# Transposes of the attention weights on array quarters, in the scores' banks, with image statistics in quarters

**Profiler page.** How to read it: one execution, slowest core, us unless ns; L and a number is a source line. 1 busy time by engine, 2 the same in 40 slices (tenths; PEclk the granted TensorE clock), 3 DMA queues, 4 the chain that set the end, 5 groups by cost and what they waited for, 6 DMA issues and landing times.

```text
span 2340.3 us, 172213 instructions
## 1 busy us (share of the span) xinstructions
PE 2192.8 (94%) x73735; PEld 1744.1 (75%) x73735; DVE 1977.9 (85%) x4342; ACT 1886.7 (81%) x3077; POOL 1661.7 (71%) x1546
## 2 busy tenths in 40 slices
PE   0399999999999999999999999999999999999998
PEld 0278777777778777777877887778877788777886
DVE  8878898888988889888898888888888888877666
ACT  0388878888788887788878888888878888788886
POOL 1367777777677776677767777777767777777775
PEclk9999999999999999999999999999999999999999
DMA  9657777677677776677767777677777777455552
GB/s 346 263 210 285 284 267 278 260 288 288 254 282 275 284 285 260 257 289 288 284 252 282 285 283 286 260 262 285 283 268 278 270 284 285 179 193 192 192 191 111
DMA packets 110782, 611.30 MB, mean 261 GB/s; under 512 B 13088, under 2 KB 13408, under 8 KB 110688
## 3 DMA queue, kind: packets, MB, share of 16 engines
q1 hardware_dynamic: 110688, 610.42, 69.7%
HBM read 404.85 MB, written 205.52 MB: 261 GB/s over the span
## 4 chain that ended last, share of the span: by engine, by line
PE 84%; issue 8%; POOL 4%; DVE 3%; ACT 1%; SPq 0%; DVEq 0%; POOLq 0%; ACTq 0%; DMA 0%
PE qk_ps L679 23%; PE v_ps L679 15%; PE y_ps L765 13%; PE pt_ps L687 12%; PE qk_ps L749 11%; PE sc_ps L731 10%; POOL xl L279 2%; DVE moments L376 1%; POOL xh L285 1%; POOL pnorm L292 0%; DVE stats L474 0%; ACT qk L597 0%; ACT prob L601 0%; DVE os L427 0%; ACT ot L624 0%
## 5 line engine op out<-in xcount | busy, mean ns | idle before, releaser
L292 POOL TENSOR_TENSOR pnorm<-prob,rinv 128x392 f32<-128x392 f32 x512 | 432.2, 844 | 588.7 <-DVE rinv L416 588.7
L279 POOL TENSOR_TENSOR xl<-xn,xh 128x784 f16<-128x784 f32 x512 | 835.8, 1632 | 0.6
L427 DVE SCALAR_TENSOR_TENSOR os<-y_ps,bias,xs 128x392 f32<-128x392 f32 x1024 | 628.5, 614 | 12.4 <-PE y_ps L765 9.7
L365 DVE BATCH_NORM_STATS2 stats<-st 128x392 f32 (+1 forms) x992 | 543.5, 557 | 4.0 <-DMA st<-x_dram 3.7
L588 ACT ACTIVATE xn<-xs,gn 128x784 f32<-128x784 f32 x428 | 466.6, 1091 | 63.1 <-issue 63.1
L624 ACT ACTIVATE ot<-qk_ps 128x392 f32<-128x392 f32 x512 | 271.0, 529 | 289.9 <-PE qk_ps L749 289.9
L285 POOL CAST xh<-xn 128x784 f16<-128x784 f32 x512 | 438.9, 857 | 78.8 <-ACT xn L588 78.8
L397 DVE TENSOR_REDUCE smax<-sc_ps 128x8 f32<-128x392 f32 x512 | 289.1, 565 | 207.6 <-PE sc_ps L731 193.8
L765 PE MATMUL y_ps<-ot,woT 64*64 64x196 f32 x8192 | 461.6, 334 | 2.6 <-DVE os L427 1.8
L597 ACT ACTIVATE qk<-qk_ps 128x784 f32<-128x784 f32 x512 | 421.5, 823 | 34.1 <-PE qk_ps L679 19.2
L679 PE MATMUL v_ps<-w_hi,xl 128*64 128x64 f16 x8192 | 444.2, 196 | 0.0
(11 more groups left out here) (78 smaller groups left out, 3150.2 us busy)
## 6 DMA issues: line engine op xcount, KB each, us to landing
xs<-x_dram SPq DMA_DIRECT2D x256, 784.0 KB, 5.4
out_dram<-os SPq DMA_DIRECT2D x256, 784.0 KB, 3.7
st<-x_dram SPq DMA_DIRECT2D x248, 784.0 KB, 6.7
id_sb<-ident_dram SPq DMA_DIRECT2D x1, 64.0 KB, 4.0
wo_sb<-wo_dram SPq DMA_DIRECT2D x2, 32.0 KB, 3.5
wq_sb<-wq_dram SPq DMA_DIRECT2D x1, 32.0 KB, 5.4
wk_sb<-wk_dram SPq DMA_DIRECT2D x1, 32.0 KB, 5.0
wv_sb<-wv_dram SPq DMA_DIRECT2D x1, 32.0 KB, 4.5
```

The source lines that it names most:

```text
L279: nc.gpsimd.tensor_tensor(slots(xl[j], w), windows(xn[j], w), slots(xh[j], w), ALU.subtract).then_inc(xl_ready, 1)
L292: nc.gpsimd.tensor_tensor(pnorm[n % 2][:, :, 0:TOK], prob[n % 2][:, :, :], rinv[n % 2][:, :].unsqueeze(2).to_broadcast([P, PAIRS, TOK]), A ...
L365: ins = nc.vector.bn_stats(stats[:, strip, c, :], st[slot][:, c * QCOL:(c + 1) * QCOL])
L427: nc.vector.scalar_tensor_tensor(po, y_ps[h][:, 0:QCOL].rearrange("p (i c) -> p i c", i=WIN), bias[:, :], px, ALU.add, ALU.add).then_inc(y ...
```

**Timings so far.**

| | before |
|---|---|
| time, median of 3 runs (lowest to highest) | 2342.38 us (2341.56 to 2343.14) |
| profiled execution: its time, its span | 2342.14 us, 2340.3 us |
| busy: PE, DVE, ACT, POOL | 2192.8, 1977.9, 1886.7, 1661.7 us |
| PE weight loads busy | 1744.1 us |
| mean granted TensorE clock | 0.989 |
| chain of waits: PE, issue, POOL, DVE | 84%, 8%, 4%, 3% of the span |
| PE's longest waits | 69.9 us for POOL xl L279 (once, in the fill), 28.0 us for ACT qk L597, 17.8 us issue ahead of the scores |

**Task.**

```python
def reference(x, wq, wk, wv, wo, bn_gamma, bn_beta, bn_mean, bn_var):    # x: 8 x 128 x 224 x 224, f32
    def _conv1x1(t, w):
        return jnp.einsum('bchw,oc->bohw', t, w)
    def _gn(v, G=32, eps=1e-5):
        B_, C_, H_, W_ = v.shape
        g = v.reshape(B_, G, C_ // G, H_, W_)
        m = jnp.mean(g, axis=(2, 3, 4), keepdims=True)
        s = jnp.var(g, axis=(2, 3, 4), keepdims=True)
        return ((g - m) / jnp.sqrt(s + eps)).reshape(v.shape)
    ...
    Q = _conv1x1(xp, wq)      # xp is _gn(x); wq, wk, wv: 64 x 128
    K = _conv1x1(xp, wk)
    V = _conv1x1(xp, wv)
    scale = mid ** (-0.5)     # mid = 64
    def to_win(t):            # windows of 7 x 7 pixels
        t = t.reshape(B, mid, nH, win, nW, win)
        return t.transpose(0, 2, 4, 3, 5, 1).reshape(B * nH * nW, win * win, mid)
    Qw, Kw, Vw = (to_win(Q), to_win(K), to_win(V))
    attn = jax.nn.softmax(jnp.einsum('nqc,nkc->nqk', Qw, Kw) * scale, axis=-1)
    ow = jnp.einsum('nqk,nkc->nqc', attn, Vw)
    ...
    y = _conv1x1(ow, wo)      # wo: 128 x 64
    inv = bn_gamma / jnp.sqrt(bn_var + BN_EPS)
    return x + y * inv[None, :, None, None] + (bn_beta - bn_mean * inv)[None, :, None, None]
```

**Patch.** The transposes become sixteen f32 products of 49 x 49 against a part of the identity, each on a quarter of the array (64 rows by 64 columns). They write into sc_ps, the two banks of the scores, in place of pt_ps. So they wait until the subtraction of the next octet has read its scores, and the scores of the octet after that wait until ScalarE has copied the transposed weights out. VectorE's step is reordered: the subtraction follows the maximum at once, one bn_stats stands behind it and the other at the end of the step, and the inverse follows the sum. The statistics of an image are aggregated in four parts, each behind the subtraction in the first step of a group, and the last group combines the four means and variances; its chain advances at every second place. A bank named tp_ps remains for one small transposition in the set-up.

```diff
@@ -101,7 +101,10 @@
         smax = sb("smax", [P, PAIRS])
         ssum = sb("ssum", [P, PAIRS])
         rinv = [sb(f"rinv{j}", [P, PAIRS]) for j in range(2)]
-        stats = sb("stats", [P, NS, CHUNKS, 6])
+        stats = sb("stats", [P, STRIPS, CHUNKS, 6])
+        part_moments = sb("part_moments", [P, 2])
+        parts = sb("parts", [P, TG, 2])
+        part_off = sb("part_off", [P, TG])
         gn = sb("gn", [P, 2])
         gn_next = sb("gn_next", [P, 2])
         moments = sb("moments", [P, BLK])
@@ -133,8 +136,9 @@
 
 
         qk_ps = ps("qk_ps", [P, 2, 512])
+
         sc_ps = ps("sc_ps", [P, 2, 512])
-        pt_ps = ps("pt_ps", [P, 512])
+        tp_ps = ps("tp_ps", [P, 512])
         v_ps = ps("v_ps", [P, 512])
         y_ps = [ps(f"y_ps{j}", [P, 512]) for j in range(2)]
 
...
@@ -353,31 +359,42 @@
                 yield from chain(nc.vector.tensor_scalar(bmean[:, :].rearrange("p (a b) -> p a b", b=GN_GROUP),
                                                          bsum[:, :].unsqueeze(2).to_broadcast(
                                                              [P, BLK // GN_GROUP, GN_GROUP]),
-                                                         1.0 / GN_GROUP, None, ALU.mult), base)
+                                                         1.0 / (GN_GROUP * TG), None, ALU.mult), base)
                 yield from chain(nc.vector.transpose(dst[:, :], bmean[:, :]), base)
 
-            def take_stats(g, j, strip, chunks):
+            def take_stats(g, j, chunks):
 
                 for c in chunks:
                     slot = j % STAT_RING
                     if c == 0:
                         dve.wait_ge(st_loaded[slot], 16 * (2 * (g - 1) + j // STAT_RING + 1))
-                    ins = nc.vector.bn_stats(stats[:, strip, c, :], st[slot][:, c * QCOL:(c + 1) * QCOL])
+                    ins = nc.vector.bn_stats(stats[:, j, c, :], st[slot][:, c * QCOL:(c + 1) * QCOL])
                     if c == CHUNKS - 1:
                         ins.then_inc(st_used[slot], 1)
 
+            def strips_have_stats(g):
+                for j in range(STAT_RING):
+                    dve.wait_ge(st_used[j], 2 * g)
+
+            def take_part(n, part):
+
+                nc.vector.bn_aggr(part_moments[:, :],
+                                  stats[:, :, :, :].rearrange("p s c v -> p (s c v)")).then_inc(part_done, 1)
+                dve.wait_ge(part_done, n + 1)
+                nc.vector.tensor_copy(parts[:, part, :], part_moments[:, :]).then_inc(part_kept, 1)
+
             def group_statistics(b, base):
 
-
-                for j in range(STAT_RING):
-                    dve.wait_ge(st_used[j], 2 * (TG * (b + 1) - 1))
                 nc.vector.memset(spread[:, :], 0.0)
-
-                link(nc.vector.bn_aggr(moments[:, 0:2], stats[:, :, :, :].rearrange("p s c v -> p (s c v)")), base)
+                dve.wait_ge(part_kept, TG * (b + 1))
+                yield from chain(nc.vector.tensor_reduce(moments[:, 0:2], parts[:, :, :].rearrange("p t v -> p v t"),
+                                                         AX.X, ALU.add), base)
                 yield from group_mean(gmoments, moments, base)
-                yield from chain(nc.vector.tensor_tensor(newton[:, :], moments[:, 0:1], gmoments[:, 0:1],
+                yield from chain(nc.vector.tensor_scalar(part_off[:, :], parts[:, :, 0], gmoments[:, 0:1], None,
                                                          ALU.subtract), base)
-                yield from chain(nc.vector.tensor_tensor(spread[:, 0:1], newton[:, :], newton[:, :], ALU.mult), base)
+                yield from chain(nc.vector.tensor_tensor(part_off[:, :], part_off[:, :], part_off[:, :], ALU.mult),
+                                 base)
+                yield from chain(nc.vector.tensor_reduce(spread[:, 0:1], part_off[:, :], AX.X, ALU.add), base)
                 yield from group_mean(gspread, spread, base)
                 yield from chain(nc.vector.scalar_tensor_tensor(gvar[:, :], gmoments[:, 1:2], GN_EPS, gspread[:, 0:1],
                                                                 ALU.add, ALU.add), base)
@@ -427,18 +444,16 @@
                 nc.vector.scalar_tensor_tensor(po, y_ps[h][:, 0:QCOL].rearrange("p (i c) -> p i c", i=WIN),
                                                bias[:, :], px, ALU.add, ALU.add).then_inc(y_added, 1)
 
-            def step(g, k, last=False, stat=None, between=iter(())):
+            def step(g, k, last=False, stat=None, between=iter(()), part=None):
                 if there(k + SCORE_LEAD, last):
                     maximum(g, k + SCORE_LEAD)
-                    next(between, None)
-                if stat is not None:
-                    take_stats(*stat[:3], stat[3])
-                    next(between, None)
                 if there(k + SCORE_LEAD, last):
                     below_maximum(g, k + SCORE_LEAD)
-                    next(between, None)
+                if part is not None:
+                    take_part(*part)
+                next(between, None)
                 if stat is not None:
-                    take_stats(*stat[:3], stat[4])
+                    take_stats(*stat[:2], stat[2])
                     next(between, None)
                 if there(k + OUTPUT_LEAD, last):
                     residual(g, k + OUTPUT_LEAD, 0)
@@ -446,13 +461,17 @@
                 if there(k + SCORE_LEAD, last):
                     total(g, k + SCORE_LEAD)
                     next(between, None)
+                if there(k + SCORE_LEAD, last):
+                    inverse(g, k + SCORE_LEAD)
+                    next(between, None)
                 if there(k + OUTPUT_LEAD, last):
                     residual(g, k + OUTPUT_LEAD, 1)
                     next(between, None)
-                if there(k + SCORE_LEAD, last):
-                    inverse(g, k + SCORE_LEAD)
-
-            def body(g, strip, last=False, between=None, late=None):
+                if stat is not None:
+                    take_stats(*stat[:2], stat[3])
+                    next(between, None)
+
+            def body(g, part, more=True, last=False, between=None, late=None):
 
 
 
@@ -462,7 +481,10 @@
                     if chains.get(k) is not None:
                         between = chains[k]
                     j, c = k // 2, 2 * (k % 2)
-                    step(g, k, last, None if strip is None else (g + TG + 1, j, strip + j, [c], [c + 1]), between)
+                    if k == 0 and part is not None:
+                        strips_have_stats(g + TG)
+                    step(g, k, last, (g + TG + 1, j, [c], [c + 1]) if more else None, between,
+                         (g + TG, part) if k == 0 and part is not None else None)
 
             link(nc.vector.memset(moments[:, :], 0.0))
             link(nc.vector.memset(powers[:, :], 1.0))
...
@@ -526,9 +548,12 @@
             dve.wait_ge(w_split, 3)
             nc.vector.memset(sc_ps[:, :, :], 0.0).then_inc(sc_cleared, 1)
 
-            with dve.Fori(1, TG) as g:
+            take_part(0, 0)
+            for g in range(1, TG):
                 for j in range(STRIPS):
-                    take_stats(g, j, g * STRIPS + j, range(CHUNKS))
+                    take_stats(g, j, range(CHUNKS))
+                strips_have_stats(g)
+                take_part(g, g)
             links = -steps[0]
             for _ in group_statistics(0, 0):
                 pass
...
@@ -562,18 +592,18 @@
                     dve.wait_ge(xn_ready, OCTETS * TG * (b + 1))
                     yield from scale_shift(gn, gn_ready, base)
 
-                body(TG * b + TG - 1, strip, between=early(), late=late())
+                body(TG * b + TG - 1, TG - 1, more, between=by_twos(early()), late=late())
 
             with dve.Fori(0, B - 2) as b:
                 with dve.Fori(0, TG - 1) as t:
-                    body(TG * b + t, (t + 1) * STRIPS)
-                last_group(b, 0)
+                    body(TG * b + t, t)
+                last_group(b, True)
             with dve.Fori(0, TG - 1) as t:
-                body(TG * (B - 2) + t, (t + 1) * STRIPS)
-            last_group(B - 2, None)
+                body(TG * (B - 2) + t, t)
+            last_group(B - 2, False)
             with dve.Fori(NG - TG, NG - 1) as g:
-                body(g, None)
-            body(NG - 1, None, last=True)
+                body(g, None, False)
+            body(NG - 1, None, False, last=True)
 
 
         @block.scalar
...
@@ -605,8 +635,8 @@
                 act.wait_ge(pt_done, OCTETS * g + n + 1)
                 if n >= 2:
                     act.wait_ge(o_done, OCTETS * g + n - 1)
-                nc.scalar.activation(pt[n % 2][:, :, :],
-                                     pt_ps[:, :].rearrange("p (b t) -> p b t", t=PAD)[:, :, 0:TOK],
+                nc.scalar.activation(pt[n % 2][:, :, :].rearrange("p (d c) t -> p c d t", c=2),
+                                     sc_ps[:, :, :].rearrange("p c (d t) -> p c d t", t=P)[:, :, :, 0:TOK],
```

(39 more changed lines are left out.)

**After the run.** Change in run time: +5.0%.

The changed kernel takes 2457.41 us (2456.36 to 2461.94, 4 runs) against 2341.97 us of the kernel before on the same chip: ratio 1.0499, 95% interval 1.0486 to 1.0512, so 5% slower, 115 us. Its profiled execution has a span of 2455.0 us and a mean granted clock of 0.99, as before.

A forecast was written before the change was run, and what follows sets the result against it. The prediction took TensorE to bound the kernel: 2342 us, plus 46 us for 512 steps longer by 0.09 us, minus 15 us saved on the aggregation, gives 2373 us. The range was 2286 to 2410 us.

The forecast's parts named there:

- the way: Whole kernel: slower by over 0.2%, chance 0.61; forecast time 2373 us.
- the mechanism: TensorE's transposes, now in the scores' bank, wait for VectorE's subtraction: start 1.82 us behind the scores instead of 1.72.
- the price of the wait: TensorE's step with the wait for the subtraction: 4.23 us at the least, 0.02 us more than now.
- VectorE's order: VectorE's reordered step: next maximum comes late, a loop of about 4.34 us a step; 4.30 taken on average.
- the ordinary step: TensorE's steady step: 4.30 us on average, 0.09 us more, times 512 steps, 46 us more.
- The chain: TensorE's step: scores to subtraction's end 1.82, transposes to projection 0.51, projection to next scores 1.90: 4.23 us.
- The lateness: VectorE's next maximum: starts 5.06 us behind the scores, later than 4.86 us.
- The aggregation in four parts: VectorE's aggregation of 3.58 us, eight times, falls into quarters behind the subtraction: saves some 15 us net.
- The other side: TensorE's projection starts 0.41 us behind the quarter products' start: step 4.13 us, kernel 2286 us; faster by over 0.2%, chance 0.32.

**Why the prediction was wrong.**

The main cause of the 115 us is that TensorE, whose work sets the pace, now has to wait in each step for VectorE's subtraction, because the transposes write into the banks from which it reads. With the transposes put back on the full array in a bank of their own, and everything else as changed, the kernel took 2346.58 us; with the no-operation that carries the wait added in front of them, 2347.91 us; with the wait itself added too, 2451.29 us. So 103.4 us come from the wait alone, 4.4 us from the rest of VectorE's change, and at most 1.3 us from the no-operation. The last 6 us, from 2451.29 to 2457.41, lie between two comparisons whose intervals touch, so I give them to nothing.

The prediction had the way right (slower, 2373 us, 61%) and the mechanism, but only 31 of the 115 us, and its range ended at 2410. The step that failed is the price of the wait. Taken alone it was put at 0.02 us a step (4.23 against 4.21), 10 us in all; it costs 0.13 us a step and 0.30 us more at each end of TensorE's loop, 67 + 38 = 105 us. Another 0.07 us a step was laid on for VectorE's order, which the runs refute. Against the sum as it stands, the 84 us that it missed are 67 instead of 46 us for the ordinary step, 38 us for the loop's end that it didn't have, and 4 us lost instead of 15 us saved on the statistics, with 6 us left open. Point by point:

- TensorE bounds the kernel, and a step is the distance from the scores to the end of the subtraction, plus the transposes, plus what follows up to the next scores: right. The chain was given as 1.82 + 0.51 + 1.90 = 4.23 us. The second and third terms were met (0.52 and 1.89). The first was short, because a handover from VectorE to TensorE was taken as free: the transposes start 0.10 us after the subtraction has ended, 1.92 us behind the scores. This was so in the changed kernel and in the one with the wait alone, and also with one statistic put back between maximum and subtraction, where the subtraction ends at 2.16 us and the transposes start at 2.26. It is 0.10 x 512 = 51 us.
- A term that the sum didn't have is what the wait does at the end of TensorE's loop. Every fourth step the projection comes 0.84 us behind the start of the transposes instead of 0.52, and the step is 4.67 us where 4.24 was. This adds 0.30 us beyond the 0.13 of all steps, 126 times, 38 us. Before, and in the kernel with the transposes put back, the fourth step was only 0.03 us longer. With the wait alone it is 0.15 longer. The reason stands in the traces: TensorE's sequencer used to run ahead of the array and went round the loop while products were still queued. Before, its branch back started 0.34 us ahead of the transposes (median of 125 passes); a wait on something that has just ended takes this lead away. Now it starts 0.23 us behind their start, the first waits of the next pass end 0.78 us behind it and the projection starts at 0.84. With the wait in front of the four full transposes the three are 0.12, 0.62 and 0.68 us. So about 0.1 us of the difference is that the sequencer reaches the branch later behind sixteen quarter products (32 matmuls and 32 weight loads in the trace) than behind four products and four loads.
- VectorE's new order was priced as a loop of its own of 4.34 us a step, as its next maximum would come late, and averaged in at 4.30; worked out from its own terms, (5.06 + 0.60 + 0.57 + 0.51 + 1.90) / 2, that loop is 4.32. The lateness was right: the next maximum starts 5.02 us behind the scores (5.06 was said). But it costs next to nothing of its own: in the last image, where no statistics are taken and VectorE waits 0.36 us for the scores, the step is 4.33 us, against 4.33 to 4.35 elsewhere, and with the transposes put back the maximum is 0.82 us behind the scores and the step 4.21. That 4.30 came near the measured 4.33 is luck. With one statistic in its old place and the shared banks the kernel took 2596.62 us in its one run, so the new order is a cure for part of the wait, not a cost.
- The aggregation in four parts was to save 15 us. It saves nothing: with the transposes put back the kernel is 1.0021 (1.0011 to 1.0030) of the kernel before, 4.4 us slower. One aggregation of 3.58 us became four of 1.01 us. At the image's end the last group of sixteen steps and the one behind it become about 1 us shorter (from 73.5 and 71.4 to 72.8 and 71.0 us, medians), but each of the two ordinary groups becomes 0.85 us longer (67.50 to 68.35). The likely reason is that a part stands ahead of a residual for which the output products wait: 33.6 us in 31 times, against 1.8 us in 2.
- The other side, a projection that doesn't wait for the end of the quarter products, didn't occur: it follows 0.52 us behind their start, 0.06 us before their modelled end.

The wait can't simply be dropped. The Trainium skill, "PSUM — Partial Sum Buffer", section "PSUM bank collisions raise a hardware error", says that two engines on one bank and one group of 32 partitions collide even at different addresses; no run here shows it. So writing the quarters into the unused columns of the scores' banks without the wait wasn't tried. Quarters in a single bank of their own weren't tried either, so what quarter transposes would give without the wait stays open. With the wait they hold 0.52 us of a step where the full ones hold 0.56, and lose 0.16 us at each loop's end (0.84 against 0.68): 386 x 0.04 = 15 us gained in the other steps and 126 x 0.16 = 20 us lost, which is why the two kernels with the wait lie so close.

**What to carry to other kernels.**

On the engine that bounds the kernel, what counts in a shorter form of its work is what it must wait for: here 0.07 us less array time a step was bought with a wait whose chain (maximum, subtraction, handover) was 0.2 us longer than the engine's own way there. Before two uses share a bank, add up the other engine's chain with the 0.1 us of the handover, and compare it with the time at which the bounding engine arrives. And look at the ends of its loops: an engine that runs ahead hides them, one that waits for a fresh result shows them.

**What the runs showed of the hardware.**

Unrolling TensorE's loop from four steps to eight made the changed kernel 1.49 times as long (3660.24 us instead of 2457.41), and the one with the transposes put back 1.48 times (3471.25 instead of 2346.58). The instruction queue went from 16 packets to 767, 0.2 MB for each of 63 passes. The branch at the loop's end took 3.66 us (median) instead of 0.21, and the distance from the transposes to the projection there went from 0.84 to 4.33 us. The mean granted clock of the profiled run fell from 0.99 to 0.876, and PE was busy 2576.8 us instead of 2194.1, so a part of the loss goes with the clock. A loop of four steps, an estimated 0.1 MB as half of that, is not fetched again. The Trainium skill, "Runtime: NRT & Kernel Launch", section "Instruction fetch mechanics", gives TensorE an instruction memory of 128 KiB; the runs agree with that size, with a body of 0.1 MB that stays and one of 0.2 MB that doesn't. It also says that a taken branch to a target outside the current window of two pages waits for a fetch; the branch of 3.66 us agrees, but the body of 0.1 MB, which is more than two blocks of 16 KiB and stays, doesn't agree with two pages as the size of the window. It says too that the cost of crossing into the next block is mostly hidden. Here it doesn't look so: PE waited 240.3 us, 125 times in 63 passes, in front of the attention products alone, which don't stand at the body's end. That these waits are fetches is inferred; the changed kernel has no such wait of PE among its longest.

The end of a VectorE instruction and the start of the matmul that waits for it lie 0.10 us apart, in nearly all steps of three kernels. The branch at the end of a TensorE loop takes 0.21 us and the projection behind it starts 0.61 us after the branch did with the quarter transposes in front, 0.56 us with the full ones and the wait. This time is hidden where the sequencer is ahead of the array by more, and shows where it isn't.
